# Attention and both mixtures in one program part, with the end of the attention done by query chunk

## The edit

The attention no longer is a part of its own: its instructions of each engine stand ahead of the mixtures' in one part, and the early semaphores are cleared by the DMA-issuing engine beside the work, with one semaphore to say that they are. The last head pair's sums are gathered in two parts (tiles 0 to 3, then the rest). The first part, and the turning, copying and projecting of chunk 0, are placed behind the attention's steps 69, 71 and 72 of 84; the second part, and chunks 1 and 2, stand between the first steps of the first mixture. There the warming products are gone, chunk 1's turn and logits come at units 6 and 7 (before: 2 and 4), the gates of chunks 1 and 2 at 11 and 17 (before: 7 and 15), and the transposes of the recurrent layer's weights at units 18 and 19 (before: ahead of everything). VectorE, no longer ScalarE, copies chunk 0's turned rows. The mixture's buffers are allocated beside the attention's.

The core of the diff:

```diff
+DEN_OUT, TURN_OUT, PROJECT_OUT = 69, 71, 72
...
-    all_steps = list(first_steps) + [s for at in before for s in at] + [("den", HEADS // 2 - 1, 0)]
+    all_steps = list(first_steps) + [s for at in before for s in at]
...
+    p_den, p_turn, p_out = [bank[:, n, :] for n in (0, 4)], [bank[0:D, n, 0:3 * P] for n in (1, 5, 6)], [bank[:, n, 0:3 * D] for n in (2, 4, 5)]
+    LAST, TAIL = HEADS // 2 - 1, [(0, QT), (QT, NT)]
...
+    def sum_up(pe, part):
+
+        pe.wait_ge(sum_kept, sum_count(LAST, 0 if part == 0 else 2))
+        pe.wait_ge(w_in, W_IN)
+        if part == 0:
+            pe.wait_ge(freed_dve, len(all_steps))
+            pe.wait_ge(freed_act, len(turn_no))
+        else:
+            pe.wait_ge(exp_done, US * HEADS)
+        lo, hi = TAIL[part]
+        for y in range(lo, hi):
+            rows, at = rows_of(y), (y - lo) * GATHER
+            last = nc.tensor.matmul(p_den[part][0:rows, at:at + GATHER], sums[:, LAST, y * P:y * P + rows], gather[:, :], start=True, stop=True)
+        last.then_inc(den_full, 1)
+
+    def divide(dve, part):
+
+        dve.wait_ge(den_full, part + 1)
+        base = TAIL[part][0]
+        for rows, lo, hi in (((P, 0, QT),), ((P, QT, FULL), (TXT, FULL, NT)))[part]:
+            n = 2 * LAST + part + int(rows == TXT)
+            src = p_den[part][0:rows, (lo - base) * GATHER:(hi - base) * GATHER].rearrange("p (t e d) -> p t e d", e=2, d=DH + 1)
+            nc.vector.reciprocal(inv[0:rows, LAST, lo:hi, :], src[:, :, :, DH]).then_inc(inverted, 1)
+            dve.wait_ge(inverted, n + 1)
+            nc.vector.tensor_tensor(heads_out[0:rows, lo:hi, 2 * LAST * DH:2 * LAST * DH + 2 * DH].rearrange("p t (e d) -> p t e d", e=2), src[:, :, :, 0:DH],
+                                    inv[0:rows, LAST, lo:hi, :].unsqueeze(3).to_broadcast([rows, hi - lo, 2, DH]), ALU.mult).then_inc(divided, 1)
+
+    def turn_out(pe, k):
+
+        pe.wait_ge(divided, 2 * LAST + (1 if k == 0 else 3))
+        for t in range(*CHUNKS[k]):
+            n, rows = (t - CHUNKS[k][0]) * P, rows_of(t)
+            last = nc.tensor.transpose(p_turn[k][:, n:n + rows], heads_out[0:rows, t, :], g.eye[0:rows, 0:rows])
+        last.then_inc(out_turned, 1)
+
+    def keep_first(dve):
+
+        dve.wait_ge(out_turned, 1)
+        nc.vector.tensor_copy(outT[:, 0:width(0)], p_turn[0][:, 0:width(0)]).then_inc(first_kept, 1)
+
+    def keep_out(act, k):
+
+        act.wait_ge(out_turned, k + 1)
+        cols = slice(first_col(k), first_col(k) + width(k))
+        nc.scalar.copy(outT[:, cols], p_turn[k][:, 0:width(k)]).then_inc(outT_kept, 1)
+
+    def project(pe, k):
+
+        pe.wait_ge(first_kept, 1)
+        if k:
+            pe.wait_ge(outT_kept, k)
+        for t in range(*CHUNKS[k]):
+            at = (t - CHUNKS[k][0]) * D
+            last = nc.tensor.matmul(p_out[k][0:rows_of(t), at:at + D], outT[:, t * P:t * P + rows_of(t)], w_out[:, :], start=True, stop=True)
+        last.then_inc(out_done, 1)
+
+    def join(dve, k):
+
+        lo, full = CHUNKS[k][0], min(CHUNKS[k][1], FULL)
+        dve.wait_ge(out_done, k + 1)
+        nc.vector.tensor_tensor(hid[:, lo:full, :], hid[:, lo:full, :], p_out[k][:, 0:(full - lo) * D].rearrange("p (t d) -> p t d", d=D), ALU.add).then_inc(joined, 1)
+        if k == NCH - 1:
+            nc.vector.tensor_tensor(hid[0:TXT, FULL, :], hid[0:TXT, FULL, :], p_out[k][0:TXT, 2 * D:3 * D], ALU.add).then_inc(joined, 1)
+        dve.wait_ge(joined, k + 1 + int(k == NCH - 1))
...
-            step(("den", HEADS // 2 - 1, 0))
-
-            pe.wait_ge(divided, 2 * (HEADS // 2))
-            for k, (lo, hi) in enumerate(CHUNKS):
-                for t in range(lo, hi):
-                    n, rows = (t - lo) * P, rows_of(t)
-                    last = nc.tensor.transpose(p_turn[k][:, n:n + rows], heads_out[0:rows, t, :], g.eye[0:rows, 0:rows])
-                last.then_inc(out_turned, 1)
-            pe.wait_ge(exp_done, US * HEADS)
-            for k, (lo, hi) in enumerate(CHUNKS):
-                pe.wait_ge(outT_kept, k + 1)
-                for t in range(lo, hi):
-                    last = nc.tensor.matmul(p_out[0:rows_of(t), k, (t - lo) * D:(t - lo) * D + D], outT[:, t * P:t * P + rows_of(t)], w_out[:, :], start=True, stop=True)
-                last.then_inc(out_done, 1)
...
+            if n == DEN_OUT:
+                sum_up(pe, 0)
+            if n == TURN_OUT:
+                turn_out(pe, 0)
+            if n == PROJECT_OUT:
+                project(pe, 0)
...
+        divide(dve, 0)
+        keep_first(dve)
+        dve.wait_ge(biased, 2)
+        join(dve, 0)
...
-    WARM_TURN, WARM_LOGITS, WARM_LAYER, WARM_SCAN = 6, 3, 3, 14
-    TURN_AT, FIRST_GATES_AT, LOGITS_AT, OUT_AT, GATES_AT = 2, 3, 4, 5, 7
-
-    AT = [(-1, 0, TURN), (-1, 0, LOGITS)]
-    for k in range(NCH):
-        AT += [(UN * (k - 1) + GATES_AT if k else FIRST_GATES_AT, k, GATES), (UN * (k + 1) + OUT_AT, k, OUT)]
-        if k + 1 < NCH:
-            AT += [(UN * k + TURN_AT, k + 1, TURN), (UN * k + LOGITS_AT, k + 1, LOGITS)]
+    TURN, LOGITS, GATES, OUT, LATE = range(5)
+    WARM_SCAN, LATE_SPREAD = 14, BEHIND if feed else None
+    TURN_AT, LOGITS_AT, GATES_AT = ((-1, 6, 10), (-1, 7, 12), (4, 11, 17)) if feed else ((-1, 2, 10), (-1, 4, 12), (3, 7, 15))
+    OUT_AT, LATE_AT = [UN * (k + 1) + 5 for k in range(NCH)], [18, 19] if feed else []
...
+            split_gates(0)
+            for k in range(1, NCH):
+                norm_root(g, norm, pool, k)
             recall["set_up"](pool)
+            add_beta(0)
+            for k in range(1, NCH):
+                split_gates(k)
+                add_beta(k)
...
+            elif what == LATE and k == 0:
+                pe.wait_ge(g.late_in, LATE_IN)
+                for f in range(2):
+                    nc.tensor.transpose(p_w[:, f * P:f * P + P], g.dx[:, f, :, :].rearrange("p q d -> p (q d)"), g.eye[:])
+                    last = nc.tensor.transpose(p_w[:, (2 + f) * P:(2 + f) * P + P], g.dy[:, f, :, :].rearrange("p q d -> p (q d)"), g.eye[:])
+            elif what == LATE:
+                for f in range(2):
+                    last = nc.tensor.transpose(p_w[:, f * D:f * D + D], g.e_raw[:, f * P:f * P + P], g.eye[0:D, 0:D])
...
+            if feed and j < YR:
+                pe.wait_ge(attention["joined"], 2 + 2 * j)
...
-            pe.wait_ge(g.late_in, LATE)
-            for f in range(2):
-                nc.tensor.transpose(bank[:, 0, f * P:f * P + P], g.dx[:, f, :, :].rearrange("p q d -> p (q d)"), g.eye[:])
-                nc.tensor.transpose(bank[:, 1, f * P:f * P + P], g.dy[:, f, :, :].rearrange("p q d -> p (q d)"), g.eye[:])
-                last = nc.tensor.transpose(bank[:, 2, f * D:f * D + D], g.e_raw[:, f * P:f * P + P], g.eye[0:D, 0:D])
-            last.then_inc(turned, 1)
-        if feed:
-            keep_warm(WARM_TURN)
+            pe.wait_ge(g.cleared, 1)
             misc(0, TURN)
-            keep_warm(WARM_LOGITS)
+            attention["sum_up"](pe, 1)
             misc(0, LOGITS)
-            keep_warm(WARM_LAYER)
-            pe.wait_ge(kept_late, 3)
         else:
             recall["tensor"](pe, lambda: misc(0, TURN), lambda: misc(0, LOGITS))
         for n in range(0, UNITS_ALL + BEHIND, 2):
-            if n >= BEHIND:
+            if n >= BEHIND and n != LATE_SPREAD:
                 spread((n - BEHIND) // HALVES)
             for i in (n, n + 1):
                 for k, what in before(i):
                     misc(k, what)
                 if i < UNITS_ALL:
                     first_layer(i)
+                if feed and i == 0:
+                    attention["turn_out"](pe, 1)
+                    pe.wait_ge(looked, 1)
+                    attention["turn_out"](pe, 2)
+                if feed and i == 1:
+                    attention["project"](pe, 1)
+                    attention["project"](pe, 2)
             if n >= BEHIND:
+                if n == LATE_SPREAD:
+                    spread(0)
...
+        def keep_late(n):
+
+            act.wait_ge(misc_full, use_of[n, LATE] + 1)
+            if n == 0:
+                nc.scalar.copy(g.dxT[:, :, :].rearrange("p f n -> p (f n)"), p_w[:, 0:2 * P]).then_inc(kept_late, 1)
+                nc.scalar.copy(g.dyT[:, :, :].rearrange("p f n -> p (f n)"), p_w[:, 2 * P:4 * P]).then_inc(kept_late, 1)
+            else:
+                nc.scalar.mul(g.eT[:, :, :].rearrange("p f d -> p (f d)"), p_w[:, 0:2 * D], 1.0 / DECAY).then_inc(kept_late, 1)
+            act.wait_ge(kept_late, 2 + n)
+            act.sem_inc(misc_free, 1)
...
+            if feed and n == 0:
+                attention["keep_out"](act, 1)
+                soften(0)
+                attention["keep_out"](act, 2)
...
+        def untangle_first():
+
+            dve.wait_ge(misc_full, use_of[0, TURN] + 1)
+            nc.vector.tensor_copy(xd[:, cols_of(0)], p_turn(0)[:, 0:width(0)]).then_inc(xd_ready, 1)
+            dve.wait_ge(xd_ready, 1)
+            dve.sem_inc(misc_free, 1)
+
         if feed:
```

(123 more changed lines are left out.)

440 lines of the change are left out of this document (226 added, 214 removed).

## What the kernel has to compute

```python
h = tok(x, L0_tok_W)                        # [8, 1024, 64]
h = concatenate([h, txt], axis=1)           # [8, 1056, 64]
# attention, 8 heads of 8
q, k, v = split(layernorm(h) @ w_qkv + b_qkv)
a = softmax(q @ k.T * 64 ** -0.5) @ v
h = h + a @ w_out + b_out
# first mixture: 16 experts, hidden 128, top 2
x = layernorm(h)
w, at = softmax_and_top2(x @ gate_w + gate_b)
moe = sum(w[i] * (relu(x @ w1[at[i]] + b1[at[i]]) @ w2[at[i]] + b2[at[i]]) for i in range(2))
h = h + layernorm(x + moe) * gamma + beta
# a recurrent layer with matrix state (E, Dx, Dy), then
# the second mixture: 8 experts, hidden 256, top 2
h = h + recall(layernorm(h), E, Dx, Dy)
h = h + mixture2(layernorm(h))
```

## Baseline

| what | us |
|---|---|
| median of 3 runs (358.43 to 360.40) | 359.64 |
| the profiled execution | 359.75 |
| its span on core 0, the slowest (cores: 348.3 to 357.9) | 357.9 |
| TensorE busy, of the span | 289.8 (81%) |
| VectorE busy | 213.8 (60%) |
| ScalarE busy | 174.4 (49%) |

### Its profile

How to read it: one execution, slowest core, us unless ns; L and a number is a source line. 1 busy time by engine, 2 the same in 40 slices (tenths; PEclk the granted TensorE clock), 3 DMA queues, 4 the chain that set the end, 5 groups by cost and what they waited for, 6 DMA issues and landing times.

```text
span 357.9 us, 6872 instructions; the slowest of 8 cores (348.3 to 357.9 us)
## 1 busy us (share of the span) xinstructions
PE 289.8 (81%) x2576; PEld 139.4 (39%) x2581; DVE 213.8 (60%) x594; ACT 174.4 (49%) x337; POOL 58.5 (16%) x163
## 2 busy tenths in 40 slices
PE   8997659998998999678887978757586677699985
PEld 4453221234234234227452433423266554354442
DVE  1133788997798697101463757585987477534333
ACT  2113357986896897881145636233031112356551
POOL 3212020400300000000411012042201243300000
PEclk9899896999999899996678989898986898689997
DMA  7700550000000000000000000000000000000000
GB/s 222 223 0 0 147 156 2 4 2 2 0 2 2 2 1 4 0 2 2 1 0 0 3 0 1 2 1 1 0 2 2 0 3 2 1 0 0 14 2 19
DMA packets 5717, 7.36 MB, mean 21 GB/s; under 512 B 4090, under 2 KB 4540, under 8 KB 5428
## 3 DMA queue, kind: packets, MB, share of 16 engines
q1 hardware_dynamic: 5414, 6.81, 6.4%
q10 hardware_dynamic: 270, 0.11, 0.1%
HBM read 6.64 MB, written 0.27 MB: 19 GB/s over the span
## 4 chain that ended last, share of the span: by engine, by line
PE 25%; DVE 16%; issue 7%; POOL 4%; DVEq 0%; ACT 0%; POOLq 0%
PE bank L1045 8%; PE bank L1057 7%; DVE m_acc L1256 3%; PE bank L1022 2%; PE bank L1032 1%; PE bank L1514 1%; PE bank L1064 1%; PE bank L1007 1%; DVE k_u_all L1458 1%; DVE k_rate L1450 1%; PE bank L1522 1%; POOL k_a_rs L1497 1%; DVE k_la L1677 1%; PE bank L1012 1%; PE bank L1017 1%
## 5 line engine op out<-in xcount | busy, mean ns | idle before, releaser
L766 ACT ACTIVATE b_prob<-bank 128x512 f32<-128x512 f32 (+1 forms) x152 | 80.9, 585 | 16.9 <-PE bank L658 16.0
L785 DVE TENSOR_REDUCE b_m<-bank 128x2 f32<-128x1024 f32 x64 | 74.8, 1221 | 10.7 <-PE bank L609 10.5
L1139 ACT ACTIVATE m_hidden<-bank 128x768 f32<-128x768 f32 (+1 forms) x48 | 35.2, 757 | 25.5 <-PE bank L1045 24.8
L673 PE MATMUL bank<-b_prob,v_all 128*9 128x256 f32 x512 | 41.6, 400 | 0.0
L658 PE MATMUL bank<-q_st,k_st 64*128 64x512 bf16 (+1 forms) x216 | 31.4, 331 | 5.7 <-ACT b_prob L766 4.2
L609 PE MATMUL bank<-k_st,q_st 64*128 64x512 bf16 x128 | 25.9, 413 | 5.1 <-DVE b_m L785 3.1
L1132 ACT COPY m_gate_rows<-bank 128x384 f32<-128x384 f32 (+1 forms) x36 | 16.3, 453 | 19.9 <-PE bank L1032 19.9
L1045 PE MATMUL bank<-m_xd,n_w 64*128 64x384 f32 (+1 forms) x96 | 23.4, 567 | 1.9 <-DVE k_answer L1705 1.9
L1057 PE MATMUL bank<-m_hidden,d_w 128*64 128x384 f32 (+1 forms) x96 | 19.8, 527 | 4.2 <-DVE m_term L1247 4.2
L1045 PE MATMUL bank<-m_xd,d_w 64*128 64x384 f32 (+1 forms) x96 | 22.9, 561 | 0.0
L1247 DVE SCALAR_TENSOR_TENSOR m_term<-bank,d_b,m_gate_rows 128x384 f32<-128x384 f32 (+1 forms) x21 | 12.3, 584 | 10.6 <-PE bank L1057 6.9
(11 more groups left out here) (290 smaller groups left out, 468.4 us busy)
## 6 DMA issues: line engine op xcount, KB each, us to landing
xt<-in_x SPq DMA_DIRECT2D x1, 1152.0 KB, 7.3
xt<-in_x SPq DMA_DIRECT2D x1, 1024.0 KB, 10.9
d_w<-in_L_ffn_rows SPq DMA_DIRECT2D x1, 520.0 KB, 12.0
d_last<-in_L_ffn_last SPq DMA_DIRECT2D x1, 520.0 KB, 13.3
n_w<-in_L_ffn_rows SPq DMA_DIRECT2D x1, 516.0 KB, 4.3
n_last<-in_L_ffn_last SPq DMA_DIRECT2D x1, 516.0 KB, 5.1
d_w<-in_L_ffn_w SPq DMA_DIRECT2D x1, 512.0 KB, 6.4
n_w<-in_L_ffn_w SPq DMA_DIRECT2D x1, 512.0 KB, 7.0
```

The lines of the kernel that those rows point to most:

```text
L673: last = nc.tensor.matmul(p_o[r:r + DH + 1, cols], v_all[:, y, 2 * j + e, :], prob[:, slot(e, y), cols], start=(t == 0 and half == 0), sto ...
L766: nc.scalar.activation(prob[:, U % RING, 0:w], p_s[:, U % S_RING, 0:w], ACT.Exp, scale=float(D) ** -0.5).then_inc(exp_done, 1)
L785: nc.vector.tensor_reduce(m3[:, pair, i // 2, i % 2], out, axis=AX.X, op=ALU.max).then_inc(freed_dve, 1)
L1139: nc.scalar.activation(hidden[:, n % HR, :, 0:width(k)], p_z[:, n % ZR, :, 0:width(k)], ACT.Relu).then_inc(relu_done, 1)
```

## On the chip

The edit saved 4.6% of the run time.

The changed kernel takes 342.83 us (342.76 to 342.85, 4 runs) beside 360.02 us for the kernel before on the same chip (358.43 to 361.44): a ratio of 0.9537, 95% interval 0.9497 to 0.9577. The forecast was 349 us with a range of 343.5 to 353.5.

The account below looks back on a forecast made before the run. TensorE was taken to bound the mixtures, but to follow a chain of small steps in the 30.7 us joint before them. Shortening that to 15.7 saves 15.0 us, 4.3 come back: net 10.7 off 359.6, about 349 us, range 343.5 to 353.5.

Parts of the forecast that it names:

- new path: From the attention's last exponential to the mixture's first second-layer product: 15.7 us after the change, against 30.7 us before.
- The way to the gather: From the attention's last exponential to the gather of its sums: 2.2 us on the path after the change.
- The turns: Two thirds of the turning of the attention's output stays on the path: 1.4 us, estimated at the gather's rate.
- the projection: Two thirds of the projection of the attention's output stays on the path between attention and mixture: 2.7 us.
- 1.5 us set aside for waits: On the path between attention and mixture, waits for copies and ring slots: 1.5 us, estimated.
- a better clock as a bonus: A better clock where TensorE idled (0.50 at 165 to 170 us) could add 3 us of gain.
- 4.3 us come back: Time given back: 1 us in the attention's tail, 1.3 us for chunk turn and logits, 2 us for late transposes.
- 1 us in the attention's tail: TensorE takes about 2.9 us of early work in a tail where it idles 1.3 us of every 5: 1 us back.
- 3.3 us for work moved: Behind the mixture's first second-layer products: second chunk's turn and logits cost 1.3 us, late transposes between later units 2 us.
- strongest way to slower: Half clock at the first units makes the path 26 us, later chunks stall units 3 us: about 362 us; chance slower 0.02.

## Looking back

### Why the prediction was wrong

**The direction and the overlap held, the size did not.** Forecast were 349 us, 10.7 us less, with a range of 343.5 to 353.5 us; measured were 17.2 us less (360.02 to 342.83 us), and the time lies 0.7 us below the range. The main cause of the gain is the joint between attention and first mixture, from the last exponential to the first second-layer product: on the slowest core 31.1 us before and 12.6 after, 18.5 us less (medians over the cores 28.1 and 12.6). It is the order that does most of it, in part by way of the clock. Chunk 0 is divided, turned, projected and normed between attention units, and chunks 1 and 2 between the mixture's first-layer units. With all of that put back behind the attention, and everything else as changed, the joint was 25.2 us and the kernel took 350.85 us (one run). With only chunks 1 and 2 put ahead of the mixture the joint was 19.4 us and the time 349.79 us. With only chunk 0 put back the gain was gone by the slowest core (ratio 0.9966), and the median core kept about 4 of its 17 us.

**The new path was priced at the old clock.** This is the step that failed most. The prediction summed 15.7 us for the new path; counted from the same point, the end of the last exponential at 160.37 us, it was 12.2 (to 172.60). The chain of waits of the changed kernel's slowest core shows it nearly without a gap (start us, us, what; "bank" is where products go; L744 last products of the attention, L1065 turn of the normed rows, L540 gather, L1070 logits, L1111 first-layer units, L560 turns, L581 projection):

```profile
161.76 0.48 PE bank L744 x36
162.25 0.48 PE bank L1065 x3
162.72 1.05 PE bank L540 x10
163.78 0.66 PE bank L1070 x5
164.44 0.85 PE bank L1111 x4
165.29 0.81 PE bank L560 x6
166.10 0.85 PE bank L1111 x4
166.95 1.29 PE bank L581 x12
168.23 0.87 PE bank L1111 x4
```

The way to the gather (2.2 us), the gather (1.2) and the units (0.85 each) were as forecast. The turns were put at 1.4 us and took 0.88, the projection at 2.7 and took 1.46: the projection's price is two thirds of a row of 4.02 us at a granted clock of 0.50, and the turns' price, put at the gather's rate, is also two thirds of the turns' own row there, 2.10 us at 0.50. The new stretch runs at 1.00. That is 1.8 of the 3.5 us. Of the 1.5 us set aside for waits TensorE had 0.6 behind the gather, and the logits took 0.7 instead of about 1. The prediction named a better clock as a bonus of up to 3 us, and left it out of the sum. It also laid the half clock to a stretch "where TensorE idled"; in its own window of 165 to 170 us TensorE is busy for all of the 5 us, and what the half clock costs there is longer products.

**The clock is a part of the gain, and it came with the order.** The Trainium skill, page "TensorE: Matmul & The Clock Gate", section "What's actually happening", says that "the default state is throttled, and activity releases the throttle". The trace agrees that the clock follows what the engine does: 0.50 on all eight cores at 164 to 168 us before, with small products and waits ahead of it, and 1.00 on all eight after, with units between. By itself the clock doesn't explain the gain. With 16 filler products set into the old order the granted clock over the joint rose from 0.76 to 0.94 on one core, and its joint fell only from 28.1 to 26.5 us. By an estimate that adds the fillers' own time and the clock still missing it could have fallen by 5.4 us at most, for the chain there also goes through the other engines. With the order it counts for more: with all of the attention's end put back about 5 of the 12.6 us that the joint grew by are products at half speed, and with chunks 1 and 2 put ahead of the mixture about 4 of the 6.9 us.

**What was to come back was too much.** This is the second step that failed. The prediction let 4.3 us come back: 1 us in the attention's tail, and 3.3 us for work moved behind the first second-layer products of the mixture. The tail was right in kind: the stretch from the copy of the first sums to the end of the last exponential is 1.5 us longer (149.91 to 158.72 us before, 150.03 to 160.37 after). The 3.3 us were not there. The stage of the first mixture, from its first to its last second-layer product, grew by 1.6 us on the slowest cores, and its median over the cores fell from 53.7 to 50.2. What follows it is 2.0 us shorter on the slowest core, but that is the draw of the core: the medians are 113.7 and 113.9 us. The missing 3.3 us are not because work is free in the stage: with the transposes of the recurrent layer's weights done three times over, the stage rose by 1.1 us for 1.1 us of TensorE. But by that the six transposes that moved cost about 0.6 us (an estimate, half of what twelve took), and not 2. Two things came besides that the prediction didn't have. TensorE waits less in the stage, 9.1 of 50.2 us instead of 11.2 of 51.1 on two cores with nearly the same clock. The stage as a window (busy us of TensorE, its weight loads, VectorE, ScalarE and GpSimd, then the granted clock), the kernel before, core 3:

```profile
184.90:236.00 51.10, 39.92 (x221) 18.10 (x220) 33.95 (x124) 24.45 (x48) 9.10 (x21) 0.93 0.00 1
```

The changed kernel, core 0:

```profile
168.40:218.60 50.20, 41.08 (x234) 19.02 (x235) 36.86 (x141) 25.41 (x51) 9.48 (x22) 0.94 0.00 1
```

And the clock of the stage is higher on most cores: 0.94 to 0.97 on six of eight, against 0.87 to 0.93 on all eight before. The later places of chunk 1's turn, logits and gates are the likely reason for the shorter waits, but no run isolated them.

**What was said against it.** The prediction's strongest way to slower was a clock at half through the first units and a starved stage, 362 us. Both came to pass in a weak form when chunk 0 alone was put back: joint 23 to 27 us, stage 51.5 to 54.3 us, and by the slowest core the whole gain lost. The changed order itself stayed clear of it.

**What stays open.** The up to 9 us that the changed kernel keeps with the attention's end in its old place (by one run; by the median core 6.7 us, 353.65 to 347.0) are not fully taken apart: 2.9 us lie in the joint and 3.9 in the stage (medians). Dropping the warming products alone did nothing in the old order (360.27 and 361.19 us); the barrier and the moved transposes weren't tried by themselves. Nor was the clock held up with the attention's end in its old place in the new part, so how much of that order's loss is the clock is known from rows alone.

### What to carry to other kernels

At a joint between two stages, look at how much of the second can start on the first chunk of the first one's output, and put the remaining chunks between its units: both halves are needed. In the one program part and without the warming products, the kernel took 350.9 us with neither (one run), 349.8 with the first chunk alone hidden, no less than the kernel before with the others alone, and 342.8 with both. The slowest core's time hides part of this: read the joint (25.2, 19.4, 23 to 27 and 12.6 us) and the median core beside it. Price the products of a new, denser order at the clock that it will have, from rows with a granted clock of 1.00, and give the half-clock price as the bad case. Twelve products that only keep the clock up gave back what they cost in the old order, and no more; in the dense order the clock stayed at 1.00 through the joint without them.

### What the runs showed of the hardware that was not expected

The clock fell although TensorE had no long pause. Ahead of the fall stood 5 us in which it was busy for 3.13 us, with the attention's last products, gathers of 18 columns and turns of 128 (the kernel with chunks 1 and 2 ahead, 160 to 165 us). The section "HAM oscillation — how this bites in real kernels" of the Trainium skill's page "TensorE: Matmul & The Clock Gate" tells of long idle gaps as what lets the clock fall. Here the longest gap ahead of a product in the rows from 161.56 to 169.41 us is 0.82 us, so the fall followed many short waits between small products, and not one long one. Which of the two, the waits or the size of the products, it took, no run shows.

The same stage of the first mixture, from its first to its last second-layer product, took from 48.8 to 54.3 us, and the granted clock goes with it: 0.99 to 0.85. Within the changed kernel alone it took 50.0 to 54.3 us, at 0.97 to 0.85, with the same instructions on every core. Core 2 of the kernel with the attention's end in its old place had one of the shortest (busy us of TensorE, its weight loads, VectorE, ScalarE and GpSimd, then the granted clock):

```profile
183.50:232.30 48.80, 39.45 (x235) 18.29 (x235) 36.65 (x141) 25.30 (x51) 9.61 (x22) 0.99 0.00 1
```

Core 6 of the changed kernel, the slowest core, had one of the longest, with TensorE busy 6.4 us longer for the same products:

```profile
172.60:226.80 54.20, 45.83 (x234) 21.06 (x235) 36.82 (x141) 25.39 (x51) 9.46 (x22) 0.85 0.00 1
```

Two of eight cores were in that case after the change, and they set the time; the median core was 4 us ahead of them.
